# Nystrom attention written straight: compact 64x64 matrices on quadrants of the array, landmark products ordered by tile, last part by halves

## The chip, the cores and the metric

The kernel runs on one core of a Trainium2 chip. The metric is the device time of one execution in microseconds (us). TensorE multiplies matrices into PSUM (eight banks of 512 float32 columns on 128 partitions), VectorE, ScalarE and GpSimd (POOL) work on tiles of 128 partitions, SyncE issues the transfers.

## The reference

A stack of eight residual blocks on a stream of 2 x 1024 tokens of 128 features: polymax attention, local attention with feed-forward layers, a recurrence, the local attention again, Nystrom attention, experts, a mixed attention, and the experts again, each behind a layer norm. The change is in the Nystrom attention:

```python
q_l = _landmarks(q, nL)      # 64 means of 16 tokens each, 16 heads of 8 features
k_l = _landmarks(k, nL)
L = softmax(einsum('bhtd,bhld->bhtl', q, k_l))
P = _iterative_inv(softmax(einsum('bhld,bhmd->bhlm', q_l, k_l)))
N = softmax(einsum('bhld,bhtd->bhlt', q_l, k))
y = L @ (P @ (N @ v))
...
V = K.swapaxes(-1, -2) / denom          # _iterative_inv
for _ in range(6):
    KV = K @ V
    V = 0.25 * V @ (13.0 * I - KV @ (15.0 * I - KV @ (7.0 * I - KV)))
```

## The kernel before

Activations lie transposed: 128 features on the partitions, tokens along the columns, all float32. One program holds eight stages, planned in `plan` (L2437), and each engine walks through them; a stage begins when the one before it has added its result to the residual `resid`, through a layer norm (`ln_*`, L330 to L378).

The Nystrom stage (`nystrom_*`, L1396 to L1690) works in eight turns, a loop over two batches and four groups of four heads. Each head has 8 features on its own strip of 32 partitions (`headrows`). In a turn:

- POOL copies the group's weights and the normed input to fixed places (L1068 to L1070), behind the residual of the turn before. TensorE projects queries, keys and values (L1079, L1083), ScalarE collects them (L1095, L1097, L1099).
- VectorE takes the landmark means (L1614 to L1617). TensorE scores landmarks with landmarks (L1423), two heads above one another on 64 partitions each, two such pairs. A softmax follows (L1621 to L1626).
- For the inverse, each pair of heads is laid out as one 128x128 matrix with two 64x64 blocks on its diagonal and zeros beside them (L1630). Sums and transposes (L1428, L1431) give the start value (L1634 to L1640). Six Newton steps follow in a loop: TensorE forms products (L1439) and VectorE subtracts them from a multiple of the identity or scales them (L1648, L1652, L1659, L1660). The two engines take turns.
- Row maxima of the key scores are taken first (L1458, L1664, L1668) and put into the landmark queries (L1462, L1671), so that the exponential needs no subtraction. The scores of all keys with the landmarks go head by head (L1466: eight tiles of 128 tokens for one head, then the next head), ScalarE takes the exponential of a head when it is complete (L1589), and the sums with the values follow head by head (L1473), then the division (L1674, L1676) and the inverse times the values (L1479, L1680).
- The same for the queries: maxima (L1485, L1684), shift rows (L1389) added to the queries (L1688), scores (L1496), exponentials (L1592), values (L1504).
- ScalarE copies the results (L1527), TensorE spreads their sums (L1515), ScalarE inverts these through logarithm and exponential (L1535, L1539), VectorE multiplies (L1548), TensorE projects (L1519), VectorE adds to the residual (L1572).

The order on each engine is the order of the program text, and the semaphores order the engines. SyncE loads the stage's two weight tiles ahead of the stage. A float32 matmul of the program is two matmul instructions in the trace, each with its weight load.

Of the kernel before, what the change touches and what calls it, by code (L numbers as in the profile page):

```python
# [14 lines left out]
ALU = mybir.AluOpType  # L15
# [1380 lines left out]
def nystrom_pool(pool, k, a):  # L1396
    group_pool_clear(pool, k, a)
    with pool.Fori(0, B) as b:
        with pool.Fori(0, GROUPS) as g:
            group_pool_stage(pool, k, b, g, a.gi + b * GROUPS + g)  # L1400


def mat(k, n, pair):
    return k.g.mats[n][:, 128 * pair:128 * pair + 128]


K_BD, K_T, V_, V_T, T_1, A_T, T_2, T_3 = range(8)


def nystrom_tensor(pe, k, a):  # L1410
    nc, s = k.nc, k.s
    follow(pe, k, a.after)
    lq, lk, lqs = k.g.lm[:, 0:NL], k.g.lm[:, NL:2 * NL], k.g.lm[:, 2 * NL:3 * NL]
    with pe.Fori(0, B) as b:
        with pe.Fori(0, GROUPS) as g:
            gi = a.gi + b * GROUPS + g
            it = b * GROUPS + g
            group_tensor_project(pe, k, gi)

            pe.wait_ge(s.e_lm, it + 1)  # L1420
            for j in range(GH):
                half = 64 * (j % 2)
                i = nc.tensor.matmul(k.ps[half:half + 64, BANK * (j // 2):BANK * (j // 2) + NL], lq[headrows(j), :],  # L1423
                                     lk[headrows(j), :], start=True, stop=True)
            i.then_inc(s.e_kmm, 1)

            pe.wait_ge(s.e_knorm, it + 1)
            nc.tensor.matmul(bank(k, 2, cols=2 * NL), k.m.block64, k.g.kn[:, :], start=True, stop=True).then_inc(s.e_kmm, 1)  # L1428
            pe.wait_ge(s.e_kbd, it + 1)
            for p in range(2):  # L1430
                i = nc.tensor.transpose(k.ps[:, BANK * 3 + 128 * p:BANK * 3 + 128 * p + 128], mat(k, K_BD, p), k.m.ident)  # L1431
            i.then_inc(s.e_kmm, 1)
            hold(pe, k, s.e_start, it + 1)
            with pe.Fori(0, INV_STEPS) as step:
                n = it * INV_STEPS + step

                def product(bk, lhs, rhs):
                    for p in range(2):
                        i = nc.tensor.matmul(k.ps[:, BANK * bk + 128 * p:BANK * bk + 128 * p + 128], mat(k, lhs, p),  # L1439
                                             mat(k, rhs, p), start=True, stop=True)  # L1440
                    return i

                pe.wait_ge(s.e_v, n)
                product(0, K_T, V_)
                product(1, V_, K_T).then_inc(s.e_prod, 1)
                pe.wait_ge(s.e_less, n * 3 + 1)
                product(2, A_T, T_1).then_inc(s.e_applied, 1)
                pe.wait_ge(s.e_less, n * 3 + 2)
                product(3, A_T, T_2).then_inc(s.e_applied, 1)
                pe.wait_ge(s.e_less, n * 3 + 3)  # L1450
                product(4, V_T, T_3)
                product(5, T_3, V_T).then_inc(s.e_newv, 1)
            pe.wait_ge(s.e_v, (it + 1) * INV_STEPS)

            for j in range(GH):
                half = 64 * (j % 2)
                for n in range(NCH):
                    i = nc.tensor.matmul(k.ps[half:half + 64, BANK * (2 * (j // 2) + n):BANK * (2 * (j // 2) + n) + CH],  # L1458
                                         lq[headrows(j), :], k.g.kk[headrows(j), CH * n:CH * n + CH], start=True, stop=True)
            i.then_inc(s.e_nmm, 1)  # L1460
            pe.wait_ge(s.e_nvec, it * 4 + 1)
            nc.tensor.matmul(bank(k, 4, cols=NL), k.g.mc2[:, :], k.m.negfold[:, 0:NL], start=True, stop=True).then_inc(s.e_nmm, 1)  # L1462
            pe.wait_ge(s.e_nvec, it * 4 + 2)
            for j in range(GH):
                for t in range(TILES):
                    i = nc.tensor.matmul(k.ps[:, BANK * j + NL * t:BANK * j + NL * t + NL],  # L1466
                                         k.g.kk[headrows(j), 128 * t:128 * t + 128], lqs[headrows(j), :], start=True, stop=True)
                i.then_inc(s.e_nst, 1)
            for j in range(GH):
                half = 64 * (j % 2)  # L1470
                pe.wait_ge(s.e_nexp, it * GH + j + 1)
                for t in range(TILES):
                    i = nc.tensor.matmul(k.ps[half:half + 64, BANK * (4 + j // 2):BANK * (4 + j // 2) + HP],  # L1473
                                         k.g.nt[j][:, NL * t:NL * t + NL], k.g.v[:, 128 * t + HP * j:128 * t + HP * j + HP],
                                         start=(t == 0), stop=(t == TILES - 1))
            i.then_inc(s.e_nmm, 1)
            pe.wait_ge(s.e_nvec, it * 4 + 3)
            for p in range(2):
                i = nc.tensor.matmul(k.ps[:, BANK * 6 + HD * p:BANK * 6 + HD * p + HD], mat(k, V_T, p),  # L1479
                                     k.g.nv[:, HD * p:HD * p + HD], start=True, stop=True)  # L1480
            i.then_inc(s.e_nmm, 1)

            for j in range(GH):
                for t in range(TILES):
                    i = nc.tensor.matmul(k.ps[:, BANK * j + NL * t:BANK * j + NL * t + NL],  # L1485
                                         k.g.q[headrows(j), 128 * t:128 * t + 128], lk[headrows(j), :], start=True, stop=True)
                i.then_inc(s.e_lscore, 1)
            pe.wait_ge(s.e_nvec, it * 4 + 4)
            pe.wait_ge(s.grp_maxed, a.first_max + it + 1)
            shift_rows(pe, k, 0, k.g.mcs[0])  # L1490
            pe.wait_ge(s.grp_aug, a.first_max + it + 1)
            for p in range(2):
                for n in range(NCH):
                    for par in range(2):
                        j = 2 * p + par
                        i = nc.tensor.matmul(k.ps[64 * par:64 * par + 64, BANK * (2 * p + n):BANK * (2 * p + n) + CH],  # L1496
                                             lk[headrows(j), :], k.g.qas[0][headrows(j), CH * n:CH * n + CH], start=True, stop=True)
                    i.then_inc(s.e_lst, 1)
            for p in range(2):
                for n in range(NCH):  # L1500
                    hold(pe, k, s.e_lexp, it * 4 + 2 * p + n + 1)
                    for par in range(2):
                        rows = slice(64 * par, 64 * par + 64)
                        i = nc.tensor.matmul(k.ps[headrows(2 * p + par), BANK * (4 + n):BANK * (4 + n) + CH],  # L1504
                                             k.g.za[rows, HP * p:HP * p + HP], k.g.f[2 * p + n][rows, :], start=True, stop=True)
                    i.then_inc(s.g_pv, 1)
            results_tensor(pe, k, a.first_norm + it, 4, a.first_proj + it)
# [67 lines left out]

def nystrom_scalar(act, k, a):
    nc, s = k.nc, k.s
    table(k, LN_EXP)
    follow(act, k, a.after)
    with act.Fori(0, B) as b:  # L1580
        with act.Fori(0, GROUPS) as g:
            gi = a.gi + b * GROUPS + g
            it = b * GROUPS + g
            group_scalar_collect(act, k, gi, 1.0)
            act.wait_ge(s.e_kcentred, it + 1)
            nc.scalar.activation(k.g.kn[:, :], k.g.kn[:, :], ACT.Exp).then_inc(s.e_kexp, 1)
            for j in range(GH):
                act.wait_ge(s.e_nst, it * GH + j + 1)
                nc.scalar.activation(k.g.nt[j][:, :], bank(k, j), ACT.Exp).then_inc(s.e_nexp, 1)  # L1589
            for n in range(4):  # L1590
                act.wait_ge(s.e_lst, it * 4 + n + 1)
                nc.scalar.activation(k.g.f[n][:, :], bank(k, n), ACT.Exp).then_inc(s.e_lexp, 1)  # L1592
            results_scalar(act, k, a.first_norm + it, 4, a.first_pv + (it + 1) * 4)
            inverse_scalar(act, k, a.first_norm + it, 4, a.first_inv + it * 2 * NCH)


def nystrom_vector(dve, k, a):
    nc, s = k.nc, k.s
    follow(dve, k, a.after)
    sm = k.g.sm  # L1600
    two = k.m.ident.rearrange("p (o n) -> p o n", o=1).to_broadcast([128, 2, 128])

    def pairs(ap):
        return ap.rearrange("p (a n) -> p a n", a=2)

    with dve.Fori(0, B) as b:
# [1049 lines left out]
```

## Time and profile before

| | |
|---|---|
| median of three runs | 7711.0 us (7710.5 to 7711.45) |
| profiled execution | 7722.8 us |
| its span | 7721.0 us, mean granted clock of TensorE 0.871 |
| busy: TensorE, VectorE, ScalarE, POOL | 84%, 65%, 42%, 32% of the span |
| Nystrom stage | 4920.4 to 5968.5 us of the span |

Times in the views count from the span's start. PE is TensorE, PEld its weight loads, DVE VectorE, ACT ScalarE; L12 is line 12 of the kernel before. A row of a timeline gives start, length, engine, line, operation, output and inputs, and how many instructions were merged; in brackets the idle time ahead of it and what ended that. The granted clock is a share of 2.4 GHz: 0.50 is 1.2 GHz.

### The profile page before, as it was taken

Reading aid. Unit: us, or ns where it says so; the run is one execution under the profiler, and the core shown is the slowest. Engines: PE = TensorE matmul, PEld = TensorE weight load, DVE = VectorE, ACT = ScalarE, POOL = GpSimd, SP = SyncE. Lnnn points to the kernel's source line nnn. Section 1 sums busy time; section 2 is a strip of 40 time slices with the busy share of each in tenths; the row PEclk is TensorE's granted clock in tenths of the full one; section 3 lists DMA queues with packets and bytes.
Section 4 is the critical chain, followed back from the end, with each engine's and each line's share of the span. In section 5 each row is a group of like instructions: output and inputs, shape, how many; then the busy total and the mean of one; then the engine's idle time right before and its main releaser. Section 6 shows DMA issues by size and latency. Waiting matters only on the chain.

```text
span 7721.0 us, 222704 instructions
## 1 busy us (share of the span) xinstructions
PE 6506.7 (84%) x99776; PEld 4026.9 (52%) x99776; DVE 4999.6 (65%) x6160; ACT 3263.0 (42%) x4768; POOL 2485.7 (32%) x1722
## 2 busy tenths in 40 slices
PE   7879999999997657999999999677777679888886
PEld 2236666666663214666666666455555434444344
DVE  7878889999994447888888888222222144655631
ACT  7855556666563004556565555100101114334231
POOL 0035566666662225656656655000000000000000
PEclk8889999999998769999999999665656679889896
DMA  0011111111110001111111111000000100000001
GB/s 16 1 34 34 46 48 45 48 41 50 49 39 33 0 0 50 44 41 47 42 49 48 37 48 39 7 0 0 0 0 12 37 12 1 1 1 1 1 12 49
DMA packets 85134, 204.99 MB, mean 27 GB/s; under 512 B 17424, under 2 KB 42256, under 8 KB 81936
## 3 DMA queue, kind: packets, MB, share of 16 engines
q1 hardware_dynamic: 84240, 191.50, 8.4%
q8 instruction: 753, 12.34, 0.7%
q14 instruction: 141, 1.16, 0.1%
HBM read 64.56 MB, written 1.05 MB: 8 GB/s over the span
## 4 chain that ended last, share of the span: by engine, by line
PE 69%; DVE 16%; ACT 7%; issue 6%; POOL 1%; DMA 1%; DVEq 0%; POOLq 0%; SPq 0%; ACTq 0%
PE ps L690 13%; PE ps L738 9%; PE ps L787 4%; PE ps L1439 4%; PE ps L707 4%; PE ps L753 3%; PE ps L797 3%; PE ps L1767 2%; PE ps L776 2%; DVE g_kn L1930 2%; PE ps L721 2%; PE ps L1785 2%; DVE g_mcs L1930 2%; PE ps L2283 1%; PE ps L2313 1%
## 5 line engine op out<-in xcount | busy, mean ns | idle before, releaser
L646 POOL TENSOR_TENSOR b_sp<-b_raw,b_tab 128x512 f32<-128x512 f32 x768 | 1175.6, 1553 | 148.3 <-ACT b_raw L828 143.2
L690 PE MATMUL ps<-b_wqkv,b_xs 128*128 128x512 f32 x2304 | 1136.7, 616 | 20.2 <-DMA b_xs<-b_y 9.9
L738 PE MATMUL ps<-b_vp,b_pt 32*32 32x64 f32 x24576 | 730.6, 216 | 35.2 <-issue 26.3
L738 PE MATMUL ps<-b_v,b_pt 32*32 32x64 f32 x24576 | 723.7, 214 | 38.0 <-issue 38.0
L652 POOL TENSOR_TENSOR b_a<-b_a,b_inv 128x1024 f32<-128x1024 f32 x192 | 490.3, 2554 | 790.6 <-DVE b_a L1007 790.6
L738 PEld LDWEIGHTS ps<-b_vp,b_pt 32*32 32x32 f32 x24576 | 554.0, 105 | 332.8 <-issue 328.9
L940 DVE TENSOR_TENSOR b_a<-b_raw,b_tab 128x1024 f32<-128x1024 f32 x384 | 606.7, 1580 | 86.8 <-ACT b_raw L828 84.5
L1951 ACT ACTIVATE g_pr<-ps 128x512 f32<-128x512 f32 x704 | 366.7, 604 | 664.3 <-PE ps L1767 607.7
L690 PEld LDWEIGHTS ps<-b_wqkv,b_xs 128*128 128x128 f32 x2304 | 409.5, 191 | 436.7 <-issue 394.4
L828 ACT COPY b_raw<-ps 128x1024 f32<-128x1024 f32 x384 | 388.6, 1012 | 574.0 <-PE ps L690 572.5
L656 POOL TENSOR_TENSOR b_p<-b_p,b_st 128x512 f32<-128x512 f32 x384 | 448.9, 1169 | 504.6 <-DVE b_st L1034 504.2
L738 PEld LDWEIGHTS ps<-b_v,b_pt 32*32 32x32 f32 x24576 | 566.4, 105 | 39.8 <-issue 39.7
L336 POOL COPY ln<-resid 64x512 f32 x32 | 19.4, 606 | 1652.2 <-DVE resid L2018 1119.3
L787 PE MATMUL ps<-b_kt,b_qt 64*32 64x64 f32 x24576 | 349.9, 226 | 155.9 <-ACT b_kt L859 82.2
L944 DVE TENSOR_REDUCE b_ss<-b_sq 128x16 f32<-128x1024 f32 x384 | 457.1, 1190 | 0.0
L1007 DVE TENSOR_TENSOR b_a<-b_a,b_sp 128x1024 f32<-128x1024 f32 x384 | 455.2, 1226 | 0.0
L787 PEld LDWEIGHTS ps<-b_kt,b_qt 64*32 64x32 f32 x24576 | 278.4, 106 | 308.6 <-issue 306.1
L1029 DVE SCALAR_TENSOR_TENSOR b_p<-ps,b_band 128x512 f32<-128x512 f32 x384 | 262.6, 684 | 269.3 <-PE ps L787 266.7
L1439 PE MATMUL ps<-g_m 128*128 128x128 f32 x1152 | 316.3, 448 | 139.6 <-DVE g_m L1648 89.8
L707 PEld LDWEIGHTS ps<-b_o,b_wo 128*128 128x128 f32 x3072 | 372.7, 192 | 94.6 <-issue 94.5
L833 ACT ACTIVATE b_sq<-ps 128x1024 f32<-128x1024 f32 x384 | 392.5, 1022 | 0.0
L753 PE MATMUL ps<-squares,b_a 128*128 128x128 f32 x3072 | 380.1, 276 | 9.4 <-issue 7.4
(335 smaller groups left out, 12266.8 us busy)
## 6 DMA issues: line engine op xcount, KB each, us to landing
b_vp<-b_v SPq DMA_DIRECT2D x192, 384.0 KB, 3.5
b_vp<-b_v SPq DMA_DIRECT2D x192, 128.0 KB, 3.4
m_w<-in_wexp SPq DMA_DIRECT2D x32, 578.0 KB, 4.5
b_wqkv<-in_watt SPq DMA_DIRECT2D x12, 1536.0 KB, 7.8
b_xs<-b_y SPq DMA_DIRECT2D x384, 32.0 KB, 2.8
f_x<-b_y SPq DMA_DIRECT2D x96, 128.0 KB
b_wf<-in_wffn SPq DMA_DIRECT2D x12, 537.5 KB
b_wo<-in_watt SPq DMA_DIRECT2D x12, 512.0 KB, 4.9
```

Of the source, the lines that this page charges most:

```text
L646: m = nc.gpsimd.tensor_tensor(out[:, :, c, :], raw[:, :, 1 - c, :], sin, ALU.mult)
L652: nc.gpsimd.tensor_tensor(keys, keys, wide(k.b.inv[:, 16:32], LD), ALU.mult).then_inc(s.t_sin, 1)
L656: nc.gpsimd.tensor_tensor(pr, pr, wide(k.b.st[:, 8 * h:8 * h + 8], 64), ALU.subtract).then_inc(s.t_sub, 1)
L690: m = nc.tensor.matmul(bank(k, at[name] + n), xs[:, :], k.b.wqkv[:, INNER * part + 512 * n:INNER * part + 512 * n + 512], start=True, stop ...
L707: m = nc.tensor.matmul(bank(k, t.wo, cols=128), k.b.wo[:, 128 * a8:128 * a8 + 128], k.b.o[:, 128 * a8:128 * a8 + 128], start=(a8 == 0), st ...
L738: m = nc.tensor.matmul(k.ps[rows, BANK * t.pv + 64 * head:BANK * t.pv + 64 * head + 64], pt[rows, head % 2, head // 2 % 4, c, :], v[rows, ...
L753: m = nc.tensor.transpose(k.ps[:, BANK * to + 128 * a8:BANK * to + 128 * a8 + 128], qk[:, INNER * i + 128 * a8:INNER * i + 128 * a8 + 128] ...
L787: m = nc.tensor.matmul(k.ps[32 * j:32 * j + 32, BANK * (t.s + r) + 64 * a8:BANK * (t.s + r) + 64 * a8 + 64], k.b.qt[64 * r:64 * r + 64, 12 ...
L940: nc.vector.tensor_tensor(out, src, cos, ALU.mult).then_inc(s.t_cos, 1)
L944: nc.vector.tensor_reduce(k.b.ss[:, 16 * i:16 * i + 16], k.b.sq[:, INNER * i:INNER * i + INNER].rearrange("p (h d) -> p h d", d=LD), AX.X, ...
L1007: nc.vector.tensor_tensor(av[:, half], av[:, half], k.b.sp[:, half], ALU.add).then_inc(s.t_rot, 1)
L1439: i = nc.tensor.matmul(k.ps[:, BANK * bk + 128 * p:BANK * bk + 128 * p + 128], mat(k, lhs, p), mat(k, rhs, p), start=True, stop=True)
```

## The change

The loops of the stage become straight code of eight turns (`nystrom_turn` names what a turn uses). The block-diagonal 128x128 matrices become compact: 64 columns for each pair, a product for each head on the quadrant of the array that its 64 partitions give (`per_head`). The products of keys and of queries with the landmarks run over the tiles in the outer loop and over the four heads in the inner one, with one signal behind them all (two halves for the queries). Maxima, shift rows, additions, scores and exponentials of the last part go by halves of 512 tokens. POOL's copies go; TensorE reads `xn` and the weights in place. The queries and keys of the next turn are projected behind the value products and collected behind the last exponential of this turn. The row maxima products no longer wait for the last scaling of the inverse. In the diff, cut to its core:

```diff
+def per_head(k, bk, lhs, rhs, cols, width):
+    for p in range(2):
+        for par in range(2):
+            rows = slice(64 * par, 64 * par + 64)
+            i = nc.tensor.matmul(k.ps[rows, BANK * bk + width * p:BANK * bk + width * p + width],
+                                 lhs[rows, NL * p:NL * p + NL], rhs[rows, cols * p:cols * p + width], start=True, stop=True)
+    return i
+def keys_queries_tensor(k, t):
+    for part in range(2):
+        for n in range(NCH):
+            i = nc.tensor.matmul(bank(k, 4 + 2 * part + n), t.w[:, 128 * part:128 * part + 128], t.x[:, CH * n:CH * n + CH],
+                                 start=True, stop=True)
+        i.then_inc(s.grp_qk, 1)
 def nystrom_tensor(pe, k, a):
+    keys_queries_tensor(k, turns[0])
+    for t, new in zip(turns, turns[1:] + [None]):
+        if it:
+            pe.wait_ge(s.g_acc, t.norm)
+        for n in range(TILES):
+            i = nc.tensor.matmul(k.ps[:, 128 * n:128 * n + 128], t.x[:, 128 * n:128 * n + 128], t.w[:, 256:384], start=True, stop=True)
+        i.then_inc(s.grp_v, 1)
+        pe.wait_ge(s.e_lm, it + 1)
...
+        for step in range(INV_STEPS):
+            n = it * INV_STEPS + step
+            if step:
+                pe.wait_ge(s.e_v, n)
+            per_head(k, 0, m[K_T], m[V_], NL, NL)
+            per_head(k, 1, m[V_], m[K_T], NL, NL).then_inc(s.e_prod, 1)
+            pe.wait_ge(s.e_less, n * 3 + 1)
+            per_head(k, 2, m[A_T], m[T_1], NL, NL).then_inc(s.e_applied, 1)
+            pe.wait_ge(s.e_less, n * 3 + 2)
+            per_head(k, 3, m[A_T], m[T_2], NL, NL).then_inc(s.e_applied, 1)
+            pe.wait_ge(s.e_less, n * 3 + 3)
+            per_head(k, 4, m[V_T], m[T_3], NL, NL)
+            per_head(k, 5, m[T_3], m[V_T], NL, NL).then_inc(s.e_newv, 1)
+        for n in range(NCH):
+            for j in range(GH):
+                half, to = 64 * (j % 2), BANK * (2 * (j // 2) + n)
+                i = nc.tensor.matmul(k.ps[half:half + 64, to:to + CH], lq[headrows(j), :], k.g.kk[headrows(j), CH * n:CH * n + CH],
+                                     start=True, stop=True)
+        i.then_inc(s.e_nmm, 1)
+        pe.wait_ge(s.e_v, (it + 1) * INV_STEPS)
+        pe.wait_ge(s.e_nvec, it * 4 + 1)
...
+        for n in range(TILES):
+            for j in range(GH):
+                i = nc.tensor.matmul(k.ps[:, BANK * j + NL * n:BANK * j + NL * n + NL], k.g.kk[headrows(j), 128 * n:128 * n + 128],
+                                     lqs[headrows(j), :], start=True, stop=True)
+        i.then_inc(s.e_nst, 1)
+        for p in range(2):
+            pe.wait_ge(s.e_nexp, it * GH + 2 * p + 2)
+            for n in range(TILES):
+                for par in range(2):
...
+        i.then_inc(s.e_nmm, 1)
+        for n in range(4):
+            for j in range(GH):
...
+        i.then_inc(s.e_lscore, 1)
+        pe.wait_ge(s.e_nvec, it * 4 + 3)
+        per_head(k, 6, m[V_T], k.g.nv, HD, HD).then_inc(s.e_nmm, 1)
+        pe.wait_ge(s.e_nvec, it * 4 + 4)
...
+        for c in range(NCH):
+            pe.wait_ge(s.grp_aug, t.max + c + 1)
+            for j in range(GH):
+                half, to = 64 * (j % 2), BANK * (4 + 2 * c + j // 2)
+                i = nc.tensor.matmul(k.ps[half:half + 64, to:to + CH], lk[headrows(j), :],
+                                     k.g.qas[0][headrows(j), CH * c:CH * c + CH], start=True, stop=True)
+            i.then_inc(s.e_lst, 1)
...
+        if new is not None:
+            keys_queries_tensor(k, new)
+        results_tensor(pe, k, t.norm, 0)
 def nystrom_scalar(act, k, a):
...
+        act.wait_ge(s.e_nst, it + 1)
+        for j in range(GH):
+            nc.scalar.activation(k.g.nt[j][:, :], bank(k, j), ACT.Exp).then_inc(s.e_nexp, 1)
...
+        inverse_scalar(act, k, t.norm, 0, t.inv)
+        if new is not None:
+            nystrom_collect(act, k, new, True)
 def nystrom_vector(dve, k, a):
...
+        dve.wait_ge(s.e_knorm, it + 1)
+        nc.vector.tensor_tensor(pairs(both(m[V_T])), pairs(k.g.kn[:, :]), wide(sm[:, 8:10], NL), ALU.mult)
+        dve.wait_ge(s.e_kmm, it * 3 + 3)
+        nc.vector.tensor_copy(both(m[K_T]), bank(k, 3, cols=2 * NL))
+        nc.vector.tensor_tensor(pairs(both(m[V_])), pairs(bank(k, 3, cols=2 * NL)), wide(sm[:, 8:10], NL),
+                                ALU.mult).then_inc(s.e_start, 1)
...
+                return nc.vector.scalar_tensor_tensor(pairs(both(m[out])), fold, -diagonal,
+                                                      pairs(bank(k, bk, cols=2 * NL)), ALU.mult, ALU.subtract)
...
+        for c in range(NCH):
+            dve.wait_ge(s.e_lscore, it * NCH + c + 1)
             for j in range(GH):
...
             i.then_inc(s.grp_maxed, 1)
```

## Rows read from the trace of the kernel before

**Rows 1.** Line L1068, once a turn, and the stage's last residual in the timeline.
```profile
L1068 POOL COPY g_ws<-g_w x8: 502/507/507, 4920.4 to 5836.5; 128x384 f32 x8
...
5966.94 1.52 DVE L1572 SCALAR_TENSOR_TENSOR resid<-ps,resid 128x512 f32 x2 [1.35 <-PE ps L1519]
```

**Rows 2.** Windows of the third turn: length, busy of five engines, granted clock, DMA.
```profile
5200.00:5209.30 9.30, 6.58 (x24) 5.41 (x24) 2.35 (x6) 0.00 (x0) 0.00 (x0) 0.50 0.00 0
5263.90:5275.40 11.50, 11.49 (x65) 11.37 (x65) 0.00 (x0) 1.79 (x3) 0.00 (x0) 0.50 0.00 0
5295.40:5300.50 5.10, 3.76 (x18) 3.49 (x18) 1.22 (x1) 0.00 (x0) 0.00 (x0) 0.64 0.00 0
5300.50:5305.60 5.10, 5.10 (x32) 1.34 (x32) 0.00 (x0) 2.17 (x4) 0.00 (x0) 1.00 0.00 0
```

**Rows 3.** Timeline of the third turn, its start.
```profile
5183.46 0.51 POOL L1068 COPY g_ws<-g_w 128x384 f32 x1 [130.42 <-DVE resid L1572]
...
5190.68 1.11 ACT L1097 ACTIVATE g_k<-ps,cols 128x1024 f32<-128x1024 f32 x1 [1.75 <-PE ps L1079]
5191.83 1.22 DVE L1614 TENSOR_REDUCE g_lm<-g_q 128x64 f32<-128x1024 f32 x1 [8.61 <-ACT g_k L1097]
...
5194.58 0.34 PE L1423 MATMUL ps<-g_lm 32*64 32x64 f32 x8 [2.15 <-DVE g_lm L1617]
```

**Rows 4.** Timeline of the third turn, into and through one Newton step.
```profile
5199.28 0.34 DVE L1640 TENSOR_SCALAR g_m<-ps,g_sm 128x128 f32<-128x128 f32 x1
5200.05 2.07 PE L1439 MATMUL ps<-g_m 128*128 128x128 f32 x8 [1.99 <-DVE g_m L1640]
5202.16 0.42 DVE L1652 COPY g_m<-ps 128x256 f32<-128x256 f32 x1 [2.54 <-PE ps L1439]
5202.50 0.41 DVE L1648 SCALAR_TENSOR_TENSOR g_m<-squares,ps 128x256 f32<-128x256 f32 x1
5202.96 1.22 PE L1439 MATMUL ps<-g_m 128*128 128x128 f32 x4 [0.84 <-DVE g_m L1648]
5204.22 0.42 DVE L1648 SCALAR_TENSOR_TENSOR g_m<-squares,ps 128x256 f32<-128x256 f32 x1 [1.32 <-PE ps L1439]
...
5209.35 2.08 PE L1439 MATMUL ps<-g_m 128*128 128x128 f32 x8 [0.85 <-DVE g_m L1660]
```

**Rows 5.** Timeline of the third turn, landmark products with keys and values.
```profile
5255.90 3.71 PE L1458 MATMUL ps<-g_k,g_lm 32*64 32x512 f32 x16 [0.85 <-DVE g_m L1660]
...
5259.70 2.48 DVE L1664 TENSOR_REDUCE g_sm<-ps 128x1 f32<-128x1024 f32 x2 [3.86 <-PE ps L1458]
...
5263.91 11.53 PE L1466 MATMUL ps<-g_lm,g_k 32*128 32x64 f32 x64 [0.31 <-DVE g_lm L1671]
5267.62 0.60 ACT L1589 ACTIVATE g_nt<-ps 128x512 f32<-128x512 f32 x1 [71.67 <-PE ps L1466]
...
5275.37 5.83 PE L1473 MATMUL ps<-g_v,g_nt 128*64 128x32 f32 x64
```

**Rows 6.** Timeline of the third turn, last part.
```profile
5295.42 3.76 PE L1389 MATMUL ps<-squares,g_mcs 128*128 128x128 f32 x16 [0.88 <-DVE g_mcs L1684]
...
5300.49 1.96 PE L1496 MATMUL ps<-g_qas,g_lm 32*64 32x512 f32 x16 [1.31 <-DVE g_qas L1688]
...
5302.39 3.22 PE L1504 MATMUL ps<-g_f,g_za 64*32 64x512 f32 x16
...
5306.28 1.98 PE L1515 MATMUL ps<-g_y,squares 128*128 128x512 f32 x4 [0.68 <-ACT g_y L1527]
...
5308.80 1.14 ACT L1539 ACTIVATE g_rec<-g_rec 128x512 f32<-128x512 f32 x2
...
5312.10 1.52 DVE L1572 SCALAR_TENSOR_TENSOR resid<-ps,resid 128x512 f32 x2 [1.35 <-PE ps L1519]
```

**Rows 7.** Costliest groups by form in the third turn: a VectorE operation of 128 columns.
```profile
L1622 DVE TENSOR_TENSOR g_kn<-ps,g_sm 128x128 f32<-128x128 f32 x1 | 0.3, 291 | 0.0
```

**Rows 8.** Waits in the mixed attention (6300 to 7420): total us, times, longest us.
```profile
PEld ps L1767 <- issue: 25.1, 30, 1.7
```

More of the change, by code:

```diff
@@ L1397, in nystrom_pool, with nystrom_turn @@
     group_pool_clear(pool, k, a)
[L1398 to L1407, printed above, removed]
+K_T, V_, V_T, T_1, A_T, T_2, T_3 = range(7)
+def per_head(k, bk, lhs, rhs, cols, width):
+    nc = k.nc
+    for p in range(2):
[4 more added lines that the diff above has]
+    return i
+def nystrom_turn(k, a, it):
+    b, g = it // GROUPS, it % GROUPS
+    at = b * BCOL + PAD
+    return bundle(it=it, gi=a.gi + it, norm=a.first_norm + it, inv=a.first_inv + it * 2 * NCH, max=a.first_max + it * NCH,
+                  pv=a.first_pv + it * 4, proj=a.first_proj + it, x=k.xn[:, at:at + T], resid=k.resid[:, at:at + T],
+                  w=k.g.w[:, 384 * g:384 * g + 384], wp=k.g.wp[:, 128 * g:128 * g + 128])
+def keys_queries_tensor(k, t):
+    nc, s = k.nc, k.s
+    for part in range(2):
[3 more added lines that the diff above has]
+        i.then_inc(s.grp_qk, 1)
 def nystrom_tensor(pe, k, a):
@@ L1412, in nystrom_tensor @@
     follow(pe, k, a.after)
+    pe.wait_ge(s.loaded, a.loaded)
+    pe.wait_ge(s.pads, a.pads)
     lq, lk, lqs = k.g.lm[:, 0:NL], k.g.lm[:, NL:2 * NL], k.g.lm[:, 2 * NL:3 * NL]
[L1414 to L1420, printed above, removed]
-            for j in range(GH):
-                half = 64 * (j % 2)
-                i = nc.tensor.matmul(k.ps[half:half + 64, BANK * (j // 2):BANK * (j // 2) + NL], lq[headrows(j), :],
-                                     lk[headrows(j), :], start=True, stop=True)
[L1425 to L1429, printed above, removed]
-            for p in range(2):
[L1431 to L1507, printed above, removed]
@@ L1573, in project_vector, with nystrom_collect @@
     i.then_inc(s.grp_done, 1)
+def nystrom_collect(act, k, t, queries):
+    nc, s = k.nc, k.s
+    if queries:
+        act.wait_ge(s.grp_qk, t.gi * 2 + 1)
+        nc.scalar.copy(k.g.q[:, :], bank(k, 4, 2)).then_inc(s.grp_ready, 1)
+        act.wait_ge(s.grp_qk, t.gi * 2 + 2)
+        nc.scalar.activation(k.g.kk[:, :], bank(k, 6, 2), ACT.Identity, bias=k.kone).then_inc(s.grp_ready, 1)
+    else:
+        act.wait_ge(s.grp_v, t.gi + 1)
+        nc.scalar.activation(value_columns(k.g.v[:, :]), value_columns(bank(k, 0, 2)), ACT.Copy).then_inc(s.grp_ready, 1)
 def nystrom_scalar(act, k, a):
@@ L1579, in nystrom_scalar @@
     follow(act, k, a.after)
[L1580 to L1594, printed above, removed]
+    turns = [nystrom_turn(k, a, it) for it in range(ITERS)]
+    nystrom_collect(act, k, turns[0], True)
+    for t, new in zip(turns, turns[1:] + [None]):
+        it = t.it
+        nystrom_collect(act, k, t, False)
+        act.wait_ge(s.e_kcentred, it + 1)
+        nc.scalar.activation(k.g.kn[:, :], k.g.kn[:, :], ACT.Exp).then_inc(s.e_kexp, 1)
+        act.wait_ge(s.e_nst, it + 1)
+        for j in range(GH):
+            nc.scalar.activation(k.g.nt[j][:, :], bank(k, j), ACT.Exp).then_inc(s.e_nexp, 1)
+        for c in range(NCH):
+            act.wait_ge(s.e_lst, it * NCH + c + 1)
+            for p in range(2):
+                nc.scalar.activation(k.g.f[2 * c + p][:, :], bank(k, 4 + 2 * c + p), ACT.Exp).then_inc(s.e_lexp, 1)
+        for c in range(NCH):
+            act.wait_ge(s.g_pv, t.pv + 2 * c + 2)
+            if it:
+                act.wait_ge(s.g_acc, t.norm)
+            nc.scalar.copy(k.g.y[:, CH * c:CH * c + CH], bank(k, c)).then_inc(s.g_y, 1)
+        inverse_scalar(act, k, t.norm, 0, t.inv)
+        if new is not None:
+            nystrom_collect(act, k, new, True)
 def nystrom_vector(dve, k, a):
@@ L1599, in nystrom_vector @@
     follow(dve, k, a.after)
[L1600 to L1601 removed]
+    dve.wait_ge(s.pads, a.pads)
+    sm, m = k.g.sm, k.g.mats
+    fold = k.m.negfold[:, 0:NL].rearrange("p (o n) -> p o n", o=1).to_broadcast([128, 2, NL])
+    ch = Chain(dve, s.e_own)
     def pairs(ap):
         return ap.rearrange("p (a n) -> p a n", a=2)
[L1606 to L1690 removed]
@@ L2473, in plan @@
             kinds, pv = {"E": (1, 4), "G": (3, MIX)}[stage]
-            n.maxed += kinds * B * GROUPS
+            n.maxed += max(kinds, NCH) * B * GROUPS
             n.norm += kinds * B * GROUPS
```

193 lines of the change are left out of this document (116 added, 77 removed).

## The prediction

> **What bounds the kernel now.** The change touches one of eight stages, the Nystrom attention, so I located that stage first. The occurrences of the line that starts a turn (one batch and one group of four heads) show eight turns, one every 130.9 us, and the last addition to the residual ends at 5968.5: 1048.0 us from 4920.4, 14% of the span of 7721.0 [rows 1]. Nothing of the next stage runs before that end, so a microsecond saved here is saved on the whole. Then the windows of the third turn: TensorE runs at 1.2 GHz (granted 0.50) through the inverse and the landmark products, gets back to 2.4 GHz only inside the shift products (0.64 over that stretch) and keeps it in the last part (1.00) [rows 2]. Last the timeline of that turn. It is one chain: never do two engines have long work side by side. TensorE and VectorE hand the six Newton steps to each other [rows 4], the landmark products stand alone on TensorE [rows 5], and the next turn starts only after the residual of this one: POOL copies, projections, collection, 8.4 us before VectorE sees its first reduction [rows 3]. So every piece of this chain is on the path, and the new turn is summed piece by piece in the same way.
>
> **The change, part by part.** Times are us; "depth" is how many instructions follow each other on the same part of the array (a float32 product is two instructions).
>
> *Turn boundary.* From POOL's first copy (5183.46) to VectorE's first reduction (5191.83) are 8.4 [rows 3]. POOL's three copies go; TensorE reads the normed input and the weights where they lie. Queries and keys of the next turn are projected ahead of the sums of this turn, and ScalarE collects them behind its last exponential, beside VectorE's division and TensorE's output projection. What is left on the path is their place in TensorE's queue, 8 instructions at 0.43 (four take 1.98 with their fill in the sum products [rows 6]): 3.4, counted in the last part below. The value projection moves beside VectorE's two landmark reductions, where it lies already. SyncE's two weight loads don't move, and POOL goes from clearing to its wait for the next stage.
>
> *Reductions to the first Newton product.* Now 8.2 (5191.83 to 5200.05). The 256-wide copy and four scalings become three 128-wide operations at about 0.29 each [rows 7], 0.6 less, and the 0.4 between VectorE's last scaling (ends 5199.62) and the loop's first product [rows 4] goes with the loop. The compact transposes lie beside VectorE's reduction. New: 7.1.
>
> *Newton steps.* Now 9.3 each: 8 instructions in 2.07, VectorE's copy and subtraction 0.75, 4 in 1.22, 0.42, the same again, 8 in 2.07, 0.75, and hand-overs of 0.05 [rows 4]. From 2.07 and 1.22 a full-size instruction costs 0.21, with 0.37 of fill. The change turns each full product of two heads into two 64x64 products on two diagonal quadrants: 16 instructions where there were 8, each streaming 64 columns, half of 0.21, so 0.107 at the same clock. If the quadrants run beside each other, depth is 8 and 4. The fill I take as 0.28 (below the 0.37, since half the weights are loaded; the small landmark scores, eight instructions on four strips, end after 0.34 in all [rows 3]). That gives 1.14 and 0.71. VectorE works on 128 columns for 256: 0.29 for 0.42 [rows 7], 0.50 for 0.75. A step is 1.14 + 0.50 + 0.71 + 0.29 + 0.71 + 0.29 + 1.14 + 0.50 and eight hand-overs, 5.6. Six are 33.8, less the last scaling (0.6), which no longer stands ahead of the next product: 33.2, for 55.9 until that product now (5200.05 to 5255.90) [rows 4, 5]. This is the largest term: 22.7 a turn. That quadrants overlap, no row shows for this shape. Bounds: no overlap, 1.99 and 1.14, a step of 8.2; or both with a smaller fill, 5.2. I take overlap because the nearest rows do: the value products on two diagonal 64-row tiles, two of them into each bank, 16 instructions of 512 columns in 3.22, where one after the other takes 16 x 0.427 = 6.8 at 2.4 GHz [rows 6].
>
> In a sentence by itself: the Trainium skill, page "TensorEngine Tiling (Array Packing)", section "Restrictions and Gotchas", says that different row tiles can't access the same PSUM bank at once, and here both quadrants of a product write one bank; by that rule a step is 8.2. These value products speak against it, and so do the landmark scores at 64 partitions each (16 instructions in 1.96, four strips, two heads in a bank) [rows 6].
>
> *Landmark products.* The row maxima product now goes out right behind the last Newton product and stays 3.7; from there to the next product 4.3 of VectorE's maxima stay [rows 5]. Then the 64 small products of keys and landmarks: now 11.53, 0.18 for each, because one head's 16 instructions use one strip of 32 rows [rows 5]. Ordered by tile, consecutive products alternate over four strips: depth 16, 0.37 + 16 x 0.177 = 3.2. Ends: 3.2 to 11.5; I take 3.2, since the product ahead, in groups of four instructions a strip, runs four abreast at the same clock (16 instructions of 512 columns in 3.71, for 16 x 0.853 = 13.6 in turn) [rows 5]. What is paid back: ScalarE's four exponentials ran beside these products [rows 5], and now start when all are done. The first pair is there after 1.2; the value sums of a pair, 32 instructions on two column halves (0.09 each, 5.83 for 64 now), take 0.25 + 16 x 0.088 = 1.65, the second pair 1.4 behind it: 4.3. Value sums without overlap would be 7.1.
>
> *Last part.* From the end of the value sums (5281.2) to the residual's end (5313.6) are 32.4 now [rows 5, 6]. New, along TensorE: first half of the query products 1.8 (depth 8; VectorE's reciprocals lie beside it), inverse times values and its copy 0.9, second half 1.8, shift products 3.75 as now [rows 6], scores 1.95, values 3.2 as now [rows 6], the next queries and keys 3.4, and from the sum products to the residual's end 7.3 as now [rows 6]: 24.1. VectorE's maxima by halves (four of 256 columns, some 0.4 each between 0.29 for 128 and 1.22 for 1024 [rows 3, 7]), its two additions (0.7 each, as the residual's two in 1.52 [rows 6]) and ScalarE's exponentials all fit beside these; if one half's maxima and addition came late, 2.3 a turn would come back. ScalarE ends its last exponential 3.7 behind the start of the sum products and copies queries and keys in 1.1 each [rows 3, 6]: 1.4 ahead of the residual's end. To this I add 1.7: the clock has risen inside or behind the shift products in the old order [rows 2], a little of the new scores may still run at 1.2 GHz, and there are more hand-overs. 25.8.
>
> *Code.* Loops become straight code on all engines. The later mixed attention is written so; its longest wait of weight loads for issue is 1.7 [rows 8]. I take 0, with 1.7 a turn (14) as the other end.
>
> **Sum.** A turn: 7.1 + 33.2 + 3.7 + 4.3 + 3.2 + 4.3 + 25.8 = 81.6, for 131.0 now. The stage: about 6.3 for the first projection (the 8.4 of the boundary less some 2 for POOL's copies), 8 x 81.6, less 3.4 that the last turn doesn't project: 656 for 1048, so 392 less. Against the profiled execution (7722.8, its span 7721.0 and 1.8 around it) that is 7331. The shown runs have a median of 7711.0, 11.8 below it; I take the same gain from it: 7319, said as 7320.
>
> **Rivals.**
> *The clock stays at 1.2 GHz to the end of a turn.* For it: 11.5 us of dense small products didn't raise it [rows 2]. Against it: the shift, score and value products, which it rose in, stand back to back now. Price a turn: depth 4 of scores and 8 of values at 0.43 more, 5.1; queries and keys 3.4; sums and projection 2.6; 11 in all, 89: 7410. The opposite, a rise already in the products four abreast, gives some 5 a turn, 7280, and is within my forecast.
> *Quadrants take turns at the bank.* 8.2 a step, 2.6 x 6 a turn, 123: 7443. Against it stand [rows 6].
> *The strips don't overlap for such small products*, as their weight loads queue: 8.3, 2.8 and 7.9 a turn, 152: 7470. Against it, the small scores: eight instructions in 0.34 [rows 3].
> *Slower: each change of quadrant drains the array.* Place: the Newton products, 288 instructions a turn, where consecutive products sit on different quadrants. Price: an instruction would then cost a small product's whole length, some 0.42 (0.37 of fill and half of 0.107). The sum allows 392 / 8 = 49 a turn, so it decides from 49 / 288 = 0.17 more for each instruction; at 0.42 each a step's products take 20.2 for 3.7, a turn 99 more, and the kernel ends (99 - 49) x 8 = 400 behind the old time, 8110. Against it: value products on two tiles would have taken more than 6.8.
> The Trainium skill, the same page, section "Tiling Modes", says that a change of tiling mode, not of tile, drains the engine; by that, these products pay it once at the loop's entry and exit, and the trace's value products agree at 3.22.
>
> **How the numbers follow.** Forecast 0.74 (its own range 7270 to 7380: a step between 5.2 and 6.2, the clock's rise earlier or 3 us later, the code's 14); low clock 0.11; quadrants in turn 0.08; strips in turn 0.04; drain 0.02; no difference 0.01, if the stage's chain hid a bound that I don't see. The range goes to 7250, below the forecast's own for a smaller fill and an early clock together, and to 7420, which takes in the low clock. A difference within 0.2% (15 us) is about what a measurement of this kernel can't tell from none. Faster 0.97, same 0.01, slower 0.02.
>
> **What would show it.** Right: in the profile after, turns of about 82 us; Newton products of 16 instructions in about 1.15 and of 8 in 0.7, a step in 5.6; the key products in 3.2 and ScalarE's four exponentials behind them; no POOL copies; VectorE's first reduction directly behind the residual. Wrong: 16 instructions in 2.0 (quadrants in turn), 64 in over 6 (strips), values at 6 with granted 0.50 in the last part (clock), ScalarE's keys later than the residual, or gaps with no releaser (code).

## The result and the profile after

The changed kernel takes 7312.67 us (median of 4 runs, 7303.76 to 7320.63); the kernel before, on the same chip, 7710.75. The ratio is 0.948, 95% interval 0.947 to 0.950: 398 us less, and 7 below the forecast of 7320. The profiled execution took 7303.76, its span 7302.0.

The turn first. The line that starts it, in the view of one line (count, durations, first and last start):

```profile
L1676 DVE TENSOR_REDUCE g_lm<-g_q x8: 1210/1212/1220, 4913.4 to 5469.7; 128x64 f32<-128x1024 f32 x8
```

Seven turns in 556.3: 79.5 each, for 130.9 [rows 1] and a forecast of 81.6. The stage lasts 637.7 (from the end of POOL's clearing at 4908.3 to 5546.0), for 1048.0: 410 less. The spans of the two profiled executions differ by 419.0: 12.1 of it lie ahead of the stage, which the change doesn't touch, and 3.5 are lost again behind it. How the other executions, whose medians differ by 398, share it among the stages, no trace shows, so the experiments below are read by their turns. Now the third turn in the timeline, from the first Newton product on (the columns of [rows 3]):

```profile
5079.78 1.12 PE L1409 MATMUL ps<-g_m 64*64 64x64 f32 x16 [0.93 <-DVE g_m L1697]
5080.95 0.29 DVE L1707 COPY g_m<-ps 128x128 f32<-128x128 f32 x1 [1.22 <-PE ps L1409]
5081.49 0.69 PE L1409 MATMUL ps<-g_m 64*64 64x64 f32 x8 [0.59 <-DVE g_m L1703]
5085.36 1.12 PE L1409 MATMUL ps<-g_m 64*64 64x64 f32 x16 [0.59 <-DVE g_m L1715]
...
5112.59 3.69 PE L1485 MATMUL ps<-g_k,g_lm 32*64 32x512 f32 x16
5120.62 3.69 PE L1494 MATMUL ps<-g_lm,g_k 32*128 32x64 f32 x64 [0.32 <-DVE g_lm L1725]
5124.38 2.06 ACT L1642 ACTIVATE g_nt<-ps 128x512 f32<-128x512 f32 x4 [47.29 <-PE ps L1494]
5125.52 3.63 PE L1502 MATMUL ps<-g_v,g_nt 128*64 128x32 f32 x64 [1.20 <-ACT g_nt L1642]
5129.07 1.99 PE L1508 MATMUL ps<-g_lm,g_q 32*128 32x64 f32 x32
...
5139.37 2.45 PE L1539 MATMUL ps<-g_f,g_za 64*32 64x512 f32 x16
5141.75 3.70 PE L1428 MATMUL ps<-xn,g_w 128*128 128x512 f32 x8
5145.29 1.88 PE L1555 MATMUL ps<-g_y,squares 128*128 128x512 f32 x4
5149.63 1.13 ACT L1623 ACTIVATE g_k<-ps,cols 128x1024 f32<-128x1024 f32 x1
5149.70 1.98 PE L1547 MATMUL ps<-g_acc,g_wp 128*128 128x512 f32 x4 [2.53 <-DVE g_acc L1588]
5151.72 0.69 DVE L1750 TENSOR_TENSOR resid<-resid,ps 128x512 f32<-128x512 f32 x1 [0.17 <-PE ps L1547]
5152.33 1.21 DVE L1676 TENSOR_REDUCE g_lm<-g_q 128x64 f32<-128x1024 f32 x1
```

Against [rows 4] the products are half as long, and the next step starts 5.58 after the first instead of 9.3. Against [rows 5] the key products take 3.69 instead of 11.53, and ScalarE's exponentials, which lay beside them, now follow. The next reduction starts with the residual's end: the keys of the next turn were ready 1.6 earlier. The windows of the same turn (length, PE busy, PEld, DVE, ACT, POOL, then the granted clock, DMA share, GB/s) answer to [rows 2]:

```profile
5079.80:5112.60 32.80, 21.64 (x290) 17.21 (x290) 8.81 (x34) 0.00 (x0) 0.00 (x0) 0.50 0.01 1
5120.60:5124.40 3.80, 3.69 (x64) 3.50 (x64) 0.00 (x0) 0.02 (x1) 0.00 (x0) 0.50 0.02 4
5133.80:5137.50 3.70, 3.70 (x23) 3.48 (x19) 2.11 (x5) 0.00 (x0) 0.00 (x0) 0.50 0.00 0
5137.50:5141.80 4.30, 4.30 (x34) 1.03 (x33) 0.69 (x1) 2.65 (x5) 0.00 (x0) 0.99 0.00 0
5141.80:5152.30 10.50, 7.97 (x25) 3.80 (x24) 2.56 (x4) 4.73 (x7) 0.00 (x0) 1.00 0.01 2
```

In the inverse TensorE is busy for 21.64 of 32.80, at 1.2 GHz. The shift products (5133.80 to 5137.50) are still at 0.50; the scores and values behind them (0.99) and the projections and sums after them (1.00) have 2.4 GHz.

### The profile page after: what moved, and what is told of

It reads as the page before. It is cut to its first block, busy times and chain, and to the rows that moved or that the text cites. A ratio compares the mean times of both kernels' runs of the same rounds, so it can differ in the third digit from the quotient of the medians.

```text
span 7302.0 us, 224060 instructions
## 1 busy us (share of the span) xinstructions
PE 6195.2 (85%) x101008; PEld 3755.4 (51%) x101008; DVE 4955.8 (68%) x6168; ACT 3257.8 (45%) x4768; POOL 2470.4 (34%) x1698
## 4 chain that ended last, share of the span: by engine, by line
PE 68%; DVE 16%; ACT 7%; issue 6%; POOL 1%; DMA 1%; DVEq 0%; POOLq 0%; SPq 0%; ACTq 0%
PE ps L690 13%; PE ps L738 9%; PE ps L787 4%; PE ps L707 4%; PE ps L753 3%; PE ps L797 3%; PE ps L1829 3%; PE ps L1409 2%; PE ps L776 2%; DVE g_kn L1992 2%; PE ps L721 2%; PE ps L1847 2%; DVE g_mcs L1992 2%; PE ps L2345 2%; PE ps L2375 2%
## 5 line engine op out<-in xcount | busy, mean ns | idle before, releaser
L707 PE MATMUL ps<-b_o,b_wo 128*128 128x128 f32 x3072 | 374.4, 275 | 4.6 <-ACT b_o L880 4.6
```

The lines of the kernel that those rows point to most:

```text
L707: m = nc.tensor.matmul(bank(k, t.wo, cols=128), k.b.wo[:, 128 * a8:128 * a8 + 128], k.b.o[:, 128 * a8:128 * a8 + 128], start=(a8 == 0), st ...
```

## Experiments

Theory A is the prediction's: quadrants and strips run abreast, and a turn is one chain whose pieces add up. Edits are against the changed kernel. The turn of each kernel is the mean of seven periods of the line above. The changed kernel and those with a ratio (in brackets its 95% interval) ran four or five times, the others once.

| kernel | turn, us | time, us (before on the same chip) |
|---|---|---|
| the changed kernel | 79.5 | 7312.67 (7710.75) |
| whole_array | 102.8 | 7496.98 (7726.34) |
| by_head | 95.4 | 7445.19 (7726.34) |
| by_two | 80.1 | 7298.44 (7702.95) |
| no_halves | 85.2 | 7363.2 (7726.34) |
| quads4 | 73.9 | 7273.18 (7726.34), ratio 0.941 [0.940, 0.943] |
| between | 76.3 | 7282.04 (7713.73), ratio 0.944 [0.942, 0.946] |
| quads4_between | 70.7 | 7228.75 (7713.73), ratio 0.937 [0.936, 0.938] |
| filler | 72.0 | 7230.93 (7713.73) |
| filler_less | 71.7 | 7233.33 (7713.73) |
| warm | 65.2 | 7191.03 (7702.95), ratio 0.933 [0.932, 0.934] |
| all_newton | 66.0 | 7195.3 (7702.95), ratio 0.934 [0.933, 0.936] |
| all_warm | 58.6 | 7139.5 (7702.95), ratio 0.926 [0.925, 0.927] |

**The compact matrices alone.** The block-diagonal form is put back in the straight code: two 128x128 products (`full`) for the four on quadrants.

```diff
-            per_head(k, 0, m[K_T], m[V_], NL, NL)
+            full(k, 0, K_T, V_)
...
```

> Theory A (each piece lies on the path; the Newton products gain because two quadrants run abreast and VectorE works on half the columns): with full 128x128 products of block-diagonal matrices in the same straight code, products of 8 and 4 instructions take 2.07 and 1.22 again, a step 9.3 for 5.6, a turn some 103 us for 79.3, the kernel about 190 longer, 7500. Rival B (straight code, no holds and the earlier projection carry the gain; the small products only look shorter): a step stays below 6.5, the kernel below 7360.

The timeline of a part of a step:

```profile
5085.85 0.42 DVE L1722 SCALAR_TENSOR_TENSOR g_m<-squares,ps 128x256 f32<-128x256 f32 x1 [1.31 <-PE ps L1410]
5086.33 2.07 PE L1410 MATMUL ps<-g_m 128*128 128x128 f32 x8 [0.51 <-DVE g_m L1722]
```

A group of 8 full-size instructions takes 2.07 again and VectorE's operation 0.42, so rival B falls. The compact form on two quadrants is worth 102.8 - 79.5 = 23.3 a turn. Of these 22.1 are the six steps (54.9, from 5033.40 to 5088.33, for 32.8); the rest is the smaller work around them.

**The order by tile alone.** Keys, value sums and queries again go head by head; then in blocks of two tiles (last line of the cut).

```diff
-        for n in range(TILES):
-            for j in range(GH):
+        for j in range(GH):
+            for n in range(TILES):
...
+        for n, j in in_twos(TILES, range(GH)):
```

> The landmark products and value sums in the old order, head by head, with the same single signals. Theory A (TensorE overlaps only what alternates between strips within a few instructions): keys with landmarks 11.5 for 3.7, value sums 5.8 for 3.6, each half of the query products 5.9 for 2.0: some 18 a turn, 143 in all, about 7455. Rival C (its queue reaches far enough for 8 instructions of one strip): the halves of the query products stay at 2 to 3, only the keys go back: 10 a turn, 80 in all, about 7390.

> The landmark products, value sums and query products of the changed kernel in blocks of two tiles: two products (4 instructions) of one strip stand in a row in place of one (2 instructions); head by head they were 16 in a row for keys and value sums, 8 for the queries. Theory A (TensorE runs ahead over a few instructions, so strips abreast need only be near each other): keys 3.7, value sums 3.6, query halves 2.0, as tile by tile; turn 79.5. Rival G (only neighbours in the order overlap): half of the pairs of instructions no longer overlap: keys about 6, value sums about 4.5, halves about 3; turn about 85.

The timeline of by_head, and then of by_two:

```profile
5166.36 11.53 PE L1494 MATMUL ps<-g_lm,g_k 32*128 32x64 f32 x64 [0.31 <-DVE g_lm L1725]
5179.06 5.84 PE L1502 MATMUL ps<-g_v,g_nt 128*64 128x32 f32 x64 [1.17 <-ACT g_nt L1642]
5184.83 4.71 PE L1508 MATMUL ps<-g_lm,g_q 32*128 32x64 f32 x32
```
```profile
5116.27 3.85 PE L1497 MATMUL ps<-g_lm,g_k 32*128 32x64 f32 x64 [0.31 <-DVE g_lm L1725]
5121.30 3.65 PE L1504 MATMUL ps<-g_v,g_nt 128*64 128x32 f32 x64 [1.17 <-ACT g_nt L1642]
5124.88 2.05 PE L1509 MATMUL ps<-g_lm,g_q 32*128 32x64 f32 x32
```

With 16 instructions of one strip in a row nothing overlaps (11.53, as in [rows 5]). With 8, in the queries, a part does: 4.71, where one after the other would be 32 x 0.18 = 5.8, and tile by tile they take 1.99. This lies between the first text's A (5.9) and its rival C (2 to 3). With 4 nearly all overlap (3.85 and 2.05). So rival G falls: what matters is that other strips are near in the order, not that they are next. The order was worth 15.9 a turn.

**The halves alone.** Every wait of the last part waits for both halves.

```diff
-            pe.wait_ge(s.grp_maxed, t.max + c + 1)
+            pe.wait_ge(s.grp_maxed, t.max + NCH)
...
```

> Every wait of the last part is for both halves. Theory A (the halves let VectorE's maxima and additions lie beside TensorE): eight maxima of 0.35 come back ahead of the shift products, an addition of 0.7 ahead of the scores and a half of the exponentials ahead of the values: 4.5 a turn, 36 in all, about 7349. Rival D (order on TensorE alone sets the part): under 1 a turn, within 8.

Its timeline, in the last part of a turn:

```profile
5159.37 2.74 DVE L1739 TENSOR_REDUCE g_mcs<-ps 128x4 f32<-128x256 f32 x8 [2.10 <-PE ps L1517]
5162.17 3.78 PE L1524 MATMUL ps<-squares,g_mcs 128*128 128x128 f32 x16 [2.86 <-DVE g_mcs L1739]
5165.99 1.28 DVE L1745 TENSOR_TENSOR g_qas<-g_q,ps 128x512 f32<-128x512 f32 x2 [3.87 <-PE ps L1524]
5167.33 1.95 PE L1531 MATMUL ps<-g_qas,g_lm 32*64 32x512 f32 x16 [1.38 <-DVE g_qas L1745]
...
5169.99 2.52 PE L1539 MATMUL ps<-g_f,g_za 64*32 64x512 f32 x16 [0.72 <-ACT g_f L1646]
```

The maxima (2.74) and both additions (1.28) come onto the path: TensorE idles 2.86 and 1.38 ahead of its two groups, and 0.72 ahead of the values: 5.0 of the 5.7 that a turn is longer. A had said 4.5; rival D falls.

**All four quadrants.** The second pair of heads lies on the crossed quadrants, with banks of its own, in five of the six products.

```diff
+            a, b = par ^ (p & was), par ^ (p & to)
+            rows, out = slice(64 * a, 64 * a + 64), slice(64 * b, 64 * b + 64)
+            i = k.nc.tensor.matmul(k.ps[out, BANK * (bk + 2 * p):BANK * (bk + 2 * p) + NL], part(lhs, p)[rows, :],
+                                   part(rhs, p)[rows, :], start=True, stop=True)
...
```

> The second pair's products go to the crossed quadrants (rows 0-63 to partitions 64-127 and back) and to banks of their own, in five of the six products of a step. Theory A (quadrants run abreast whatever they share): depth falls from 8 to 4 and from 4 to 2, products of 16 take 0.69 for 1.12, the third group of 8 takes 0.48 for 0.69, a step 4.5 for 5.6; a turn 73 for 79.3; about 50 less, 7263. Rival E (a row half of the array streams for one quadrant at a time): 1.12 and 0.69 stay, a turn of 79.5, 7314.

Its timeline, TensorE's groups of one step:

```profile
5091.94 0.71 PE L1424 MATMUL ps<-g_m 64*64 64x64 f32 x16 [0.69 <-DVE g_m L1720]
5093.25 0.69 PE L1424 MATMUL ps<-g_m 64*64 64x64 f32 x8 [0.61 <-DVE g_m L1727]
5094.34 0.49 PE L1424 MATMUL ps<-g_m 64*64 64x64 f32 x8 [0.40 <-DVE g_m L1727]
5095.24 0.70 PE L1424 MATMUL ps<-g_m 64*64 64x64 f32 x16 [0.41 <-DVE g_m L1727]
```

Sixteen instructions take 0.71 on four quadrants, for 1.12 on two: four run abreast, and rival E falls. The group left on two stays at 0.69. The step is 4.62 (5091.94 to 5096.56; A had said 4.5), and the turn 5.6 shorter. Whether the second pair needs banks of its own, no run shows.

**The place of the next projection.** It goes from ahead of the sum products to the wait behind them.

```diff
+        results_tensor(pe, k, t.norm, 0)
         if new is not None:
             keys_queries_tensor(k, new)
-        results_tensor(pe, k, t.norm, 0)
         pe.wait_ge(s.g_acc, t.norm + 1)
```

> The queries and keys of the next turn are projected between the sum products and the output projection, in place of ahead of the sum products. Theory A (the end of the turn is a chain of TensorE, ScalarE and VectorE in which the 3.70 of the projection stand ahead of the sums for nothing): the sums start 2.7 earlier, TensorE's idle 2.5 ahead of the output projection takes 2.5 of the 3.7, 1.1 stay on the path: the turn falls by about 1.6, from 79.5 to 77.9, the time by 8 to 14. Rival F (the clock: without the projection TensorE does less ahead of the sums, so the granted clock of 1.00 of that stretch comes later or not at all, and sums and projections run at about twice 0.43 each): the turn stays within 0.5 or grows by up to 3.

> The second pair of heads on the crossed quadrants and the projection between sums and output projection, both. Theory A (the two gains lie at different places of the turn and add up): turn 73.9 - 1.6 = 72.3, the time about 0.940 of the kernel before less 11 us, near 7260 on the chip of the earlier runs and about 7200 to 7260 on another. Rival F (the projection's new place costs the clock): turn 73.5 to 77.

The timeline of the first of them:

```profile
5137.42 2.45 PE L1539 MATMUL ps<-g_f,g_za 64*32 64x512 f32 x16
5139.80 1.98 PE L1555 MATMUL ps<-g_y,squares 128*128 128x512 f32 x4
5141.62 3.60 PE L1428 MATMUL ps<-xn,g_w 128*128 128x512 f32 x8
5145.05 1.88 PE L1547 MATMUL ps<-g_acc,g_wp 128*128 128x512 f32 x4
```

From the start of the values to that of the output projection are 7.63, for 10.33 in the changed kernel: the sums start right behind the values, as the first of them needs only the first half's results, and TensorE no longer idles 2.53 ahead of the output projection. So 2.7, not the expected 1.6; the whole turn gains 3.2. The other 0.5 fits the clock: the output projections take 15.1 in all eight turns, for 19.5 in the changed kernel, where four of the eight take 2.65 to 3.18 in place of 1.98 (granted clock 0.68 around the first). Rival F falls. Both edits together give 70.7: the two gains, 5.6 and 3.2, add up.

**The clock.** Dummy 64x64 products fill TensorE's waits in the Newton loop, in two amounts; the output stays the same.

```diff
             per_head(k, 2, m[A_T], m[T_1], NL, NL).then_inc(s.e_applied, 1)
+            filler(k, 2)
...
```

> Dummy 64x64 products (identity by identity, into the unused bank 7) are put behind each group of products of the Newton loop, where TensorE waits for VectorE: 24, 16, 16 and 16 instructions. They are extra work, the result is the same. Rival C (the granted clock of 0.50 in the loop comes from TensorE's waits, so it rises once they are filled): clock near 1.00 in the loop, products of 16 instructions fall from 1.12 to about 0.56 and of 8 from 0.69 to about 0.35, a step from 5.58 to about 3.8, the turn from 79.5 to about 69. Theory A (as the prediction takes it: these small products run at 0.50 whatever the waits do): clock 0.50, and the fillers overhang the waits of about 0.59: 8 more instructions cost some 0.43, so a step grows by 0.7 + 3 x 0.3 = 1.6 and the turn to about 89.

> As the run with fillers, with fewer of them: 16, 8, 8 and 8 instructions, which at 0.43 for 8 just fit the waits of 0.59. Rival C (clock rises when the waits are filled): a step of about 3.8, turn about 69, or part of it where the clock rises for part of the loop only. Theory A (clock stays at 0.50): a step grows by about 0.4 from the first filler alone, turn about 82.

Timeline and windows of the first (rows whose operand is only `squares` are the fillers):

```profile
5072.37 0.68 PE L1409 MATMUL ps<-g_m 64*64 64x64 f32 x16
5072.88 0.87 PE L1409 MATMUL ps<-squares 64*64 64x64 f32 x24
5073.64 0.45 PE L1409 MATMUL ps<-g_m 64*64 64x64 f32 x8
```
```profile
5064.00:5080.60 16.60, 16.23 (x480) 15.17 (x480) 6.03 (x24) 0.00 (x0) 0.00 (x0) 1.00 0.02 3
5086.80:5090.60 3.80, 3.69 (x64) 3.50 (x64) 0.03 (x1) 0.00 (x0) 0.00 (x0) 0.50 0.02 4
```

Rival C holds, A's assumption of a fixed clock falls: with the waits filled, the granted clock in the loop goes from 0.50 to 1.00, a product of 16 from 1.12 to 0.68, a step from 5.58 to 4.21 (5072.37 to 5076.58), though TensorE does two and a half times the instructions (120 for 48). C had said 0.56 and a step of 3.8. The instructions did halve: each step of depth costs (0.68 - 0.45) / 4 = 0.058, for (1.12 - 0.69) / 4 = 0.107. The fill that is left hardly shrank, 0.22 for 0.26. With 40 fillers a step in place of 72 the turn is 71.7, for 72.0. The Trainium skill, page "TensorE: Matmul & The Clock Gate", section "What's actually happening", says that the throttled state is the default and that activity releases it; these windows agree. Behind the loop and the maxima product TensorE waits 3.4 for the landmark maxima, and the key products are back at 0.50 and 3.69. So the next kernels also fill the other long waits of a turn with dummy 128x256 products, or join the edits:

> The changed kernel with fillers in the Newton loop (24, 16, 16, 16 dummy instructions) and dummy 128x256 products in TensorE's other long waits of a turn: 2 behind the value projection, 4 and 2 in the landmark softmax, 7 in the wait for the landmark maxima, 2 in the wait for the first exponentials. Rival C (the clock follows TensorE's activity; fillers in the loop alone gave a turn of 72.0, but there the clock fell again in the wait for the maxima, and keys, value sums, queries and shift still ran at 0.50): clock near 1.00 through the turn, keys 3.69 to 1.9, value sums 3.63 to 1.8, queries 1.99 twice to 1.0, shift 3.1 to about 2: turn 65 to 67. Theory D (small products on strips and 64x64 quadrants with 64 or 32 columns cannot hold the clock, whatever stands ahead of them): the clock falls again in the keys and the turn stays at 71 to 73.

> Crossed quadrants for the second pair, the projection between sums and output projection, and the fillers in the Newton loop alone. Rival C: the step falls from 4.62 to about 3.8 (VectorE's own 0.29 to 0.49 and the hand-overs are what is left), landmark products 3.69 to 1.95; turn about 64. Theory A without the clock (crossed quadrants shorten the busy stretches, so the clock stays at 0.50 in spite of the fillers): turn 71 to 76.

> Crossed quadrants, the projection in its new place, and all the fillers. Rival C: clock near 1.00 in the whole turn, the gains add up: turn about 58, the time 16 x 0 elsewhere and some 7 x 6 below the kernel with fillers in the loop alone, near 7130. Theory D (the clock falls in the strips): turn about 64, no better than with the fillers in the loop alone.

The turns are 65.2, 66.0 and 58.6, where C said 65 to 67, 64 and 58. Timeline and windows of the last:

```profile
5065.81 3.29 PE L1439 MATMUL ps<-g_k,squares 128*128 128x256 f32 x14
5069.90 2.01 PE L1536 MATMUL ps<-g_lm,g_k 32*128 32x64 f32 x64 [0.32 <-DVE g_lm L1772]
5073.12 2.11 PE L1545 MATMUL ps<-g_v,g_nt 128*64 128x32 f32 x64
5075.16 1.12 PE L1551 MATMUL ps<-g_lm,g_q 32*128 32x64 f32 x32
5076.89 1.79 PE L1560 MATMUL ps<-g_lm,g_q 32*128 32x64 f32 x32 [0.28 <-DVE g_za L1781]
5078.61 3.78 PE L1567 MATMUL ps<-squares,g_mcs 128*128 128x128 f32 x16
```
```profile
5044.82:5063.94 19.12, 18.57 (x618) 17.46 (x614) 8.11 (x32) 0.00 (x0) 0.00 (x0) 1.00 0.02 5
5079.00:5082.30 3.30, 3.30 (x16) 3.10 (x15) 1.84 (x5) 0.00 (x0) 0.00 (x0) 0.50 0.00 0
```

Keys, value sums and the first half of the queries now run at 2.4 GHz (2.01 for 3.69, 2.11 for 3.63, 1.12 for 1.99). Theory D (small products on strips can't hold the clock) is wrong for them, but a fall comes a little later: in the second half of the queries the granted clock is 0.57 (5076.90 to 5078.70), and the shift products take 3.78 at 0.50. Ahead of that fall stood only strip, column-half and quadrant products with short waits; whether their form or the waits brought it down, no run separates. The step is 3.73 (5045.44 to 5049.17). All edits together: 58.6 a turn, 20.8 below the changed kernel, 7139.5 us: the best version, ahead of both kernels shown.

## Why the prediction was right, and where its terms were off

The mechanism held in each part that a run took alone: the compact quadrants (23.3 a turn; the prediction had 22.7 for the Newton steps), the strips (15.9, for the 19 that the rival "strips in turn" was priced at), the halves (5.7; the prediction had named only 2.3 for one late half). These three make 44.9 of the 51.4 that a turn is shorter. The other 6.5, most of it the turn's boundary without POOL's copies and with the earlier projection, no run took alone. The forecast of the stage was 392 less, the profile shows 410; 18 more, 2.1 a turn. That the median came within 7 us of the forecast is partly luck: terms too low and too high by up to 2.6 a turn offset each other, and the medians show 12 less of a gain than the stage does in the profile. By terms, predicted and as the third turn shows:

| piece of a turn, us | said | measured |
|---|---|---|
| reductions to first Newton product | 7.1 | 6.7 |
| six Newton steps | 33.2 | 32.8 |
| maxima product | 3.7 | 3.7 |
| to the next product | 4.3 | 4.3 |
| keys by landmarks | 3.2 | 3.7 |
| exponentials and value sums | 4.3 | 4.8 |
| last part | 25.8 | 23.2 |

- *Newton.* Products 1.12 and 0.69 for 1.14 and 0.71, step 5.58 for 5.6 (the prediction's own pieces add up to 5.68). The rivals are gone: "quadrants in turn" had 2.0 for a product of 16, "drain" 20.2 for the products of a step, which take 3.62. On the rule of the Trainium skill (page "TensorEngine Tiling (Array Packing)", section "Restrictions and Gotchas") that different row tiles can't access one bank at once: here two diagonal quadrants write one bank, at different partitions, and overlap: 1.12, where in turn it would be 1.99. The measurement decides.
- *Keys and value sums, both too low.* Taking the duration of an instruction that runs alone for one that runs abreast was the step that failed: on four strips (3.69 - 0.37) / 16 is 0.21 an instruction, for 0.177; on two column halves (3.63 - 0.25) / 32 is 0.106, for 0.088. Why an instruction costs more there, no run shows.
- *Last part, too high by 2.6.* The values were taken over at 3.2; by halves, with the next scores behind the first exponentials, they take 2.45 at 2.4 GHz. The allowance of 1.7 for a late clock and hand-overs was mostly not used: the scores already ran fast (1.95 at 0.99). The query products were 1.99 for 1.8, the shift 3.78 for 3.75.
- *The rival "low clock to the end of a turn"* didn't come: 0.99 and 1.00 from the scores on, though the output projection of four turns lost up to 1.2 to a fall.
- *Code.* The waits of TensorE, VectorE and ScalarE that stand on this chain all have a releaser; the 0 stands.

What the prediction didn't ask is whether 0.50 in the loop is a given. The fillers show that it isn't: with the waits filled it is 1.00, and this is the largest single gain that was left, 7.5 a turn in the loop alone.

## What to carry to other kernels

Small float32 products are cheap when neighbours in the order sit on other strips or quadrants, and all four quadrants can be used; look for at most a few instructions of one strip in a row. Price an instruction abreast from a row where it runs abreast, not alone. Where TensorE and VectorE hand short work to each other, read the granted clock of the stretch: filling TensorE's waits with dummy products can shorten its real ones (7.5 a turn here), and work that is needed anyway can go into such a wait (the next projection, 3.2).

## What was not expected of the hardware

- Doing more made the loop faster: 24, 16, 16 and 16 extra instructions a step cut it from 5.58 to 4.21, as the granted clock rose from 0.50 to 1.00.
- Overlap of strips fades with the number of one strip's instructions in a row: 4 nearly whole (3.85 for 3.69), 8 in part (4.71 for 1.99), 16 none (11.53).
- Unchanged stages differ between executions and between chips: the last operation of the stage that ends ahead of this one started at 4888.9 us before, 4877.6 after, and at 4900.6 with crossed quadrants, on a chip where the kernel before takes 7726.34.
